# Turning rows as plain fp32 and splitting them into high and low parts on the way out of PSUM

### What is the reference?

```python
h = embed_table[ids] @ proj_up.T                     # (32, 512, 64) -> (32, 512, 192)
y = layernorm(h)
Q, K, V = y @ Wq, y @ Wk, y @ Wv                     # 6 heads, 128 wide for Q and K, 64 for V
Q, K = xpos(Q, +1), xpos(K, -1)                      # rotary with decay
scores = (Q @ K.T) * 128**-0.5 * decay_mask          # causal, no softmax
out = groupnorm(scores @ V, per head over time)
h = h + (out * silu(y @ Wg)) @ Wo
z = layernorm(h)
patch = gelu(z[:, 6:] @ fc1.T + b1) @ fc2.T + b2     # 768 wide
cls = routed_experts(z[:, :6])                       # first six tokens, two candidates each
return h + concat([cls, patch])
```

### Which lines change?

The gathered embeddings, the scaled embeddings and the second normed rows are turned by PE as plain fp32. ACT copies the turned tile into the fp32r destination, which is the high part. Then DVE subtracts the high part from the PSUM tile and writes the low part beside it. The splits ahead of the turns are gone. PE turns two pieces of the normed rows, 128 and 64 columns wide, where it turned three pieces of 128; the number of the other turns stays. The feed-forward's weights are loaded in the order that the new layout of the three chunks wants. PE gets a semaphore increment between two waits in four places of a step.

```diff
-    jobs += scores[0] + [gate(0)] + [("x2_t_ready", c, 3, BACK) for c in range(3)] + [rotary(1, 2), outs[0]]
+    jobs += scores[0] + [gate(0)] + [("x2_t_ready", c, 2, BACK) for c in (0, 1, 1)] + [rotary(1, 2), outs[0]]
...
             def turn_embeddings(b):
-                pe.wait_ge(s_embsplit, 2 * (b + 1))
+                pe.wait_ge(s_emb, 64 * (b + 1))
                 for k in range(2):
                     o = take(pe, b - 1, "emb_t_ready", k)
+                    pe.sem_inc(s_apart[pe], 1)
                     for t in (2 * k, 2 * k + 1):
-                        last = nc.tensor.transpose(o[:, (t % 2) * P:(t % 2 + 1) * P], emb_split[:, t, :].bitcast(fp32),
-                                                   ident[:, :])
+                        last = nc.tensor.transpose(o[0:R, (t % 2) * P:(t % 2 + 1) * P], emb[:, t * R:(t + 1) * R], ident[:, :])
...
             def turn_norm(b):
-                pe.wait_ge(s_normsplit, 2 * (b + 1))
+                pe.wait_ge(s_ln1, 10 * (b + 1))
                 o = take(pe, b - 1, "norm_t_ready", 0)
+                pe.sem_inc(s_apart[pe], 1)
                 for t in range(NT):
-                    last = nc.tensor.transpose(o[:, t * P:(t + 1) * P], norm_split[:, t, :].bitcast(fp32), ident[:, :])
+                    last = nc.tensor.transpose(o[0:R, t * P:(t + 1) * P], emb_norm[:, t, :], ident[:, :])
...
             def turn_x2(b):
-                pe.wait_ge(s_x2s, 2 * (b + 1))
-                for c in range(3):
+                pe.wait_ge(s_x2, NT * (b + 1))
+                for c, at in ((0, slice(0, P)), (1, slice(P, D))):
                     o = take(pe, b + 1, "x2_t_ready", c)
+                    if c:
+                        pe.sem_inc(s_apart[pe], 1)
                     for t in range(NT):
-                        last = nc.tensor.transpose(o[:, t * P:(t + 1) * P], x2_split[:, t, c * P:(c + 1) * P].bitcast(fp32),
-                                                   ident[:, :])
+                        last = nc.tensor.transpose(o[0:at.stop - at.start, t * P:(t + 1) * P], x2[:, t, at], ident[:, :])
                     last.then_inc(s_x2T, 1)
...
+            def low_embeddings(b):
+                for k in range(2):
+                    at = slice(k * 256, (k + 1) * 256)
+                    dve.wait_ge(s_embhi, 2 * b + k + 1)
+                    V.tensor_tensor(emb_t[R:2 * R, at], bank_of("emb_t_ready", k)[0:R, 0:256], emb_t[0:R, at].bitcast(fp32),
+                                    ALU.subtract).then_inc(s_embt, 1)
...
+            def low_norm(b):
+                dve.wait_ge(s_normhi, b + 1)
+                V.tensor_tensor(norm_t[R:2 * R, :], bank_of("norm_t_ready", 0)[0:R, :], norm_t[0:R, :].bitcast(fp32), ALU.subtract)\
+                    .then_inc(s_normt, 1)
...
+            def low_x2(b):
+
+                for c, rows, to in ((0, slice(0, P), (slice(0, P), 2)), (1, slice(0, D - P), (slice(D - P, P), 1))):
+                    dve.wait_ge(s_x2hi, 2 * b + c + 1)
+                    V.tensor_tensor(x2_t[to[0], to[1], :], back_bank(b, "x2_t_ready", c)[rows, :], x2_t[rows, c, :].bitcast(fp32),
+                                    ALU.subtract).then_inc(s_x2t, 1)
...
                 rotary(i, 1, 1)
-                if has_back:
-                    split_x2(b)
                 states(i, 0)
                 mask(i, 0)
                 gate_product(i, 0)
+                if has_back:
+                    low_x2(b)
                 rotary(i, 1, 2)
...
                 head_variances(i, 0)
-                if has_next:
-                    split_embeddings(i + 1)
                 states(i, 1)
                 head_factors(i, 0)
                 rotary(i, 2, 1)
                 mask(i, 1)
                 if has_next:
+                    low_embeddings(i + 1)
                     statistics_ln1(i + 1)
...
                 if has_back:
                     result(b, 0)
                 if has_next:
+                    low_norm(i + 1)
                     rotary(i + 1, 0, 0)
```

More of the change, by code:

```diff
@@ L127, in build @@
         emb = sb("emb", [P, NT * R])
-        emb_split = sb("emb_split", [P, NT, 2 * R], f32r)
         emb_norm = sb("emb_norm", [P, NT, R])
-        norm_split = sb("norm_split", [P, NT, 2 * R], f32r)
         emb_t = sb("emb_t", [P, T], f32r)
@@ L162, in build @@
         x2 = sb("x2", [P, NT, D])
-        x2_split = sb("x2_split", [P, NT, 2 * D], f32r)
         x2_t = sb("x2_t", [P, 3, T], f32r)
@@ L192, in build @@
         s_emb = sem("embeddings_gathered")
-        s_embsplit = sem("embedding_split")
+        s_embhi = sem("emb_t_high")
         s_embT = sem("embedding_transposed")
@@ L198, in build @@
         s_ln1p = sem("ln1_rstd_ready")
-        s_normsplit = sem("norm_split_ready")
+        s_normhi = sem("norm_t_high")
         s_normT = sem("norm_transposed")
@@ L231, in build @@
         s_x2 = sem("x2_ready")
-        s_x2s = sem("x2_split_ready")
+        s_x2hi = sem("x2_t_high")
         s_x2T = sem("x2_transposed")
@@ L247, in build @@
                    "x2_t_ready": s_x2t, "hidden_ready": s_hid, "gn_steps": s_gn}
-        s_apart = {nc.vector: sem("dve_went_on"), nc.gpsimd: sem("pool_went_on")}
+        s_apart = {nc.vector: sem("dve_went_on"), nc.gpsimd: sem("pool_went_on"), nc.tensor: sem("pe_went_on")}
         N_FIRST, N_CENTER, N_STAGE, N_TABLES, N_CONST = 16 * 3, 16 * 6, 16 * 2, 16 * 2, 16 * 12
@@ L372, in _ @@
             load(fc1_stage[0:D - P, F:2 * F], a["fc1_t"][P:D, :], s_const)
-            load(fc1_stage[D - P:P, F:2 * F], a["fc1_t"][0:2 * P - D, :], s_const)
-            load(fc1_stage[:, 2 * F:3 * F], a["fc1_t"][D - P:D, :], s_const)
+            load(fc1_stage[D - P:P, F:2 * F], a["fc1_t"][P:D, :], s_const)
+            load(fc1_stage[:, 2 * F:3 * F], a["fc1_t"][0:P, :], s_const)
             load(fc1_b[:, :], a["fc1_b"], s_const)
@@ L534, in emb_evac @@
                     act.wait_ge(s_embT, 2 * b + k + 1)
-                    nc.scalar.activation(emb_t[:, k * 256:(k + 1) * 256], bank_of("emb_t_ready", k)[:, 0:256],
-                                         ACT.Copy).then_inc(s_embt, 1)
+                    nc.scalar.activation(emb_t[0:R, k * 256:(k + 1) * 256], bank_of("emb_t_ready", k)[0:R, 0:256],
+                                         ACT.Copy).then_inc(s_embhi, 1)
             def keep_embeddings(i):
@@ L548, in norm_evac @@
                 act.wait_ge(s_normT, b + 1)
-                nc.scalar.activation(norm_t[:, :], bank_of("norm_t_ready", 0)[:, :], ACT.Copy).then_inc(s_normt, 1)
+                nc.scalar.activation(norm_t[0:R, :], bank_of("norm_t_ready", 0)[0:R, :], ACT.Copy).then_inc(s_normhi, 1)
             def v_evac(i, t):
@@ L595, in x2_norm @@
                     act.wait_ge(s_xc, 16 * b)
-                    act.wait_ge(s_x2s, 2 * b)
+                    act.wait_ge(s_x2T, 2 * b)
                 act.wait_ge(s_ln2, 10 * b + 10)
@@ L604, in x2_evac @@
                     act.wait_ge(s_fc1, NF * b)
-                for c in range(3):
-                    act.wait_ge(s_x2T, 3 * b + c + 1)
-                    nc.scalar.activation(x2_t[:, c, :], back_bank(b, "x2_t_ready", c)[:, :], ACT.Copy).then_inc(s_x2t, 1)
+                for c, rows in ((0, P), (1, D - P)):
+                    act.wait_ge(s_x2T, 2 * b + c + 1)
+                    nc.scalar.activation(x2_t[0:rows, c, :], back_bank(b, "x2_t_ready", c)[0:rows, :], ACT.Copy)\
+                        .then_inc(s_x2hi, 1)
             def gelu(b, m):
@@ L841, in hidden @@
                 if m == 0:
-                    pe.wait_ge(s_x2t, 3 * (b + 1))
+                    pe.wait_ge(s_x2t, 2 * (b + 1))
                 o = take(pe, b + 1, "hidden_ready", m)
@@ L1060, in normalise_embeddings @@
                 dve.wait_ge(s_ln1p, b + 1)
+                if later(b):
+                    dve.wait_ge(s_normT, b)
                 V.tensor_tensor(emb_norm[:, :, :], emb[:, :].rearrange("p (t r) -> p t r", t=NT),
                                 ln1_rstd[:, :].unsqueeze(2).broadcast_to([P, NT, R]), ALU.mult).then_inc(s_ln1, 1)
[L1063 to L1066, removed]
+            def low_norm(b):
+                dve.wait_ge(s_normhi, b + 1)
+                V.tensor_tensor(norm_t[R:2 * R, :], bank_of("norm_t_ready", 0)[0:R, :], norm_t[0:R, :].bitcast(fp32), ALU.subtract)\
+                    .then_inc(s_normt, 1)
             def rotary(i, p, t):
@@ L1245, in _ @@
             V.tensor_copy(up_cen[0:D - P, 2 * R:4 * R], hb[1][0:D - P, 0:2 * R]).then_inc(s_set_dve, 1)
-            split_embeddings(0)
+            low_embeddings(0)
             for n in range(RING):
@@ L1254, in _ @@
                     normalise_embeddings(0)
+                if n == 3:
+                    low_norm(0)
             dve.wait_ge(s_tables, N_TABLES)
@@ L1269, in _ @@
             shift_ln2(B - 1)
-            split_x2(B - 1)
+            low_x2(B - 1)
             step = [0]
```

### What did one profiled run look like?

How to read it: one execution, slowest core, us unless ns; L and a number is a source line. 1 busy time by engine, 2 the same in 40 slices (tenths; PEclk the granted TensorE clock), 3 DMA queues, 4 the chain that set the end, 5 groups by cost and what they waited for, 6 DMA issues and landing times.

```text
span 1841.7 us, 39338 instructions
## 1 busy us (share of the span) xinstructions
PE 1774.2 (96%) x13180; PEld 1583.4 (86%) x13180; DVE 1358.3 (74%) x3391; ACT 724.9 (39%) x1376; POOL 736.2 (40%) x678
## 2 busy tenths in 40 slices
PE   6799999999999999999999999999999999999988
PEld 3688889888889888888988888988888898888877
DVE  3777777777777777777777777777777777787752
ACT  0344333344433344433344443334443334444333
POOL 1444443444443444444344444344444434444310
PEclk9999999999999999999999999999999999999999
DMA  6000000000000000000000000000000000000032
GB/s 203 4 4 12 12 11 9 7 12 7 12 12 9 11 7 7 12 12 11 9 7 12 7 12 12 9 11 7 7 12 12 11 9 7 11 8 12 9 116 75
DMA packets 37460, 34.40 MB, mean 19 GB/s; under 512 B 10112, under 2 KB 33088, under 8 KB 36992
## 3 DMA queue, kind: packets, MB, share of 16 engines
q1 hardware_dynamic: 33344, 29.94, 5.4%
q0 software_dynamic: 4096, 4.20, 1.1%
HBM read 21.24 MB, written 12.88 MB: 19 GB/s over the span
## 4 chain that ended last, share of the span: by engine, by line
PE 76%; DVE 15%; ACT 4%; issue 2%; POOL 1%; DMA 1%; ACTq 0%; DVEq 0%; POOLq 0%
PE resid L858 14%; PE resid L824 7%; PE ring L788 6%; PE ring L846 5%; PE ring L800 5%; PE ring L778 5%; PE ring L735 5%; PE ring L767 4%; PE ring L736 4%; PE ring L804 3%; PE ring L848 3%; ACT x L599 3%; PE ring L835 3%; DVE x_split L1032 3%; DVE rot_c L1076 3%
## 5 line engine op out<-in xcount | busy, mean ns | idle before, releaser
L483 POOL TENSOR_TENSOR kq<-rot_c,rot_s 128x512 f32<-128x512 f32 x384 | 487.9, 1274 | 499.9 <-DVE rot_s L1078 499.9
L1076 DVE TENSOR_TENSOR rot_c<-ring,cos_t 128x512 f32<-128x512 f32 x384 | 263.7, 687 | 59.0 <-PE ring L736 57.4
L858 PE MATMUL resid<-fc,hid 128*128 128x192 f32 x1536 | 278.0, 330 | 0.0
L573 ACT ACTIVATE kq_t<-ring 128x512 f32<-128x512 f32 x384 | 203.1, 605 | 160.3 <-PE ring L767 160.3
L1078 DVE TENSOR_TENSOR rot_s<-ring,sin_t 128x512 f32<-128x512 f32 x384 | 260.7, 679 | 0.0
L858 PEld LDWEIGHTS resid<-fc,hid 128*128 128x128 f32 x1536 | 248.8, 190 | 8.1 <-issue 5.3
L613 ACT ACTIVATE hid<-ring,fc_b 128x512 f32<-128x512 f32 x192 | 132.0, 688 | 244.0 <-PE ring L848 244.0
L767 PE MATMUL ring<-ident,kq 128*128 128x128 f32 x1536 | 187.3, 276 | 2.3 <-POOL kq L483 2.3
L788 PE MATMUL ring<-kq_t 128*128 128x128 f32 x1536 | 189.2, 276 | 0.2 <-DVE state L1099 0.2
L788 PEld LDWEIGHTS ring<-kq_t 128*128 128x128 f32 x1536 | 184.1, 192 | 6.0 <-issue 0.4
L767 PEld LDWEIGHTS ring<-ident,kq 128*128 128x128 f32 x1536 | 175.4, 145 | 7.1 <-POOL kq L483 2.9
(11 more groups left out here) (133 smaller groups left out, 3011.4 us busy)
## 6 DMA issues: line engine op xcount, KB each, us to landing
out<-res SPq DMA_DIRECT2D x32, 192.0 KB, 2.0
sin_t<-in_sin_t SPq DMA_DIRECT2D x1, 3072.0 KB, 18.4
out<-res SPq DMA_DIRECT2D x32, 96.0 KB
sin_t<-in_ain_t SPq DMA_DIRECT2D x8, 384.0 KB, 6.0
out<-res SPq DMA_DIRECT2D x32, 91.5 KB
emb<-in_table,ids POOLq DMA_INDIRECT x128, 2.4
kq<-in_aout_t SPq DMA_DIRECT2D x3, 576.0 KB, 5.8
cos_t<-in_cos_t SPq DMA_DIRECT2D x1, 1536.0 KB, 11.7
```

The lines of the kernel that those rows point to most:

```text
L483: nc.gpsimd.tensor_tensor(kq[:, p, t, :, :].rearrange("p g d -> p (g d)"), rot_c[:, n % 3, :], rot_s[:, n % 3, :], ALU.add).then_inc(s_rot, 1)
L573: nc.scalar.activation(kq_t[:, p % 2, j, :], bank_of("kq_t_ready", 4 * p + j)[:, :], ACT.Copy)\
L858: last = mm(hb[t // 2][:, (t % 2) * D:(t % 2 + 1) * D], hid[:, m, t * P:(t + 1) * P], fc2[:, m, :], start=False, stop=m == NF - 1, skip_gr ...
L1076: V.tensor_tensor(rot_c[:, n % 3, :].rearrange("p (g s d) -> p g s d", g=4, s=2), src, cos_t[:, t, p, :, :].unsqueeze(2).broadcast_to([P, ...
```

### How fast was the old version?

| | before |
|---|---|
| time, median of 3 | 1843.77 us (1840.49 to 1845.45) |
| span of the profiled execution | 1841.7 us |
| PE busy | 1774.2 us (96%) |
| DVE busy | 1358.3 us (74%) |
| POOL busy | 736.2 us (40%) |
| ACT busy | 724.9 us (39%) |
| chain that ended last | PE 76%, DVE 15%, ACT 4% |
| granted TensorE clock | 0.9 or more in each of 40 slices |

### Faster or slower?

Slower: a run takes 2.6% more time than it did.

The changed kernel takes 1891.5 us (median of 4, 1884.96 to 1893.13) against 1843.5 us before (median of 4, 1840.49 to 1845.45). The ratio is 1.026, with a 95% interval of 1.024 to 1.028: slower by about 48 us. The span of the profiled execution is 1888.1 us, against 1841.7 us before, and the mean granted TensorE clock was 0.994 in both profiles.

What follows compares the result with a forecast made beforehand. PE, busy 96% of the span, was taken to set the end, so its waits count. From 1844 us, less 45 us of gains plus 84 us of losses, came 1883 us, range 1866 to 1903 us, with chance 0.90 for slower.

Steps and rivals of the forecast that it cites:

- The losses: PE's waits for two low parts held back in DVE's queue: 2.75 us a step, about 84 us over 31 and 30 steps.
- the gains: On PE, two split waits (22.8 and 6.1 us) and four turns a step (16 us) go: together about 45 us.
- The wait of the first projection of the next sequence: Low part of the scaled embeddings comes behind DVE's result addition, ending at 1009.4; projection on PE waits 1.75 us a step.
- The wait of the products for the statistics: Low part of the embeddings comes behind DVE's second mask product; PE starts near 998.2 and stands still 1.0 us a step.
- the 6.1 us that PE waited for the split of the embeddings: Ahead of the turns of the embeddings: PE no longer waits for their split, a gain of 6.1 us.
- the 22.8 us of waiting for the split of the normed rows: Ahead of the turns of the normed rows: PE no longer waits for their split, a gain of 22.8 us in all.
- Nearly all of PE's idle time in the steady steps is the wait for the splits: PE in the steady steps: nearly all its idle time is the wait for the splits that the change removes.
- four turns (0.5 us): On PE, twelve turns take 1.53 us and four of them go: 0.5 us a step, 16 us in all.
- DVE's busy time: DVE loses two long SBUF passes and gets five over PSUM: about 1 us a step less, off the path.
- No wait for the low part of the normed rows: For the low part of x2 there is enough PE work between turn and use, so no wait was expected.
- the four semaphore increments a step on PE: Added on PE, without a price in the rows; with refilling PE after a wait they widen the range upwards.

### Why was the prediction right?

The changed kernel is slower, 1891.5 us against 1843.5 us (ratio 1.026), because DVE writes two of the new low parts (PSUM tile less high part) at places of its queue where other work holds them back while PE waits for them. A slower kernel was forecast by this mechanism, at 1883 us within 1866 to 1903 us. The losses were sized well and the gains some 7 to 9 us too high, which is nearly all of the 8.5 us between forecast and result.

- **Main cause: the place of the low parts in DVE's queue.** Shown by moving them and nothing else. With the low part of the scaled embeddings ahead of the group-norm means instead of behind the result addition, the kernel took 1835.7 us; with those of the embeddings ahead of the mask products instead of behind them, 1854.5 us; with both, 1805.6 us, 86 us less than the changed kernel. In the loop alone (first to last gate product) the moves gave 52.9, 31.9 and 85.2 us, so each wait cost its own time and neither hid the other.
- **The wait of the first projection of the next sequence, forecast at 1.75 us a step.** It was read from the order of the queue and three durations of the trace before: the result addition ends 0.98 us after the projection used to start, and a pass of 0.69 us follows. That makes 1.67 us; for the other 0.08 us the forecast had no row. The stretch between the second-layer product and the projection grew from 1.90 to 3.74 us, by 1.84 us: the step held. The pass's input had been there since 974.10, and it started at 978.32, 0.03 us after the addition ahead of it. That is as the Trainium skill says on the page "PSUM — Partial Sum Buffer", section "Engine vs sequencer instructions": the queues of ScalarE, VectorE and GpSimdE are strict first-in, first-out.
- **The wait of the products for the statistics, forecast at 1.0 us a step.** The times it was read from (998.2 less 997.27) make 0.93 us. The stretch from the gate product grew from 0.23 to 1.24 us, by 1.01 us. The passes of 256 columns took 0.41 us, as estimated from one of 384. Both waits were forecast at 84 us together; in the loop they cost 85.2 us.
- **The gains, forecast at 45 us, were about 37 us.** With the losses taken out the kernel takes 36.5 us less than the kernel before in runs beside it (1842.1 us), and the spans of the two profiled executions differ by 37.8 us. Two terms were mis-sized. First, the 6.1 us that PE waited for the split of the embeddings is no cost of a step: it happened once, in the set-up, and in the loop there was no such wait; after the change PE waits there for 4.6 us in the set-up just the same. Second, of the 22.8 us of waiting for the split of the normed rows only 16.5 us fell in the loop; the rest fell at the turns of the last sequence, where 4.6 us came back as a wait for ACT. So of the 12.4 us that the forecast had outside the loop, the spans show 2.7 us.
- **"Nearly all of PE's idle time in the steady steps is the wait for the splits" was too much.** Between 244 and 1700 us PE stood idle for 22.4 us, and 14.4 us of that was this wait, all of it for the normed rows; 6.5 us was a wait for DVE's gate product. The forecast's sum did not use the sentence, and it stayed unharmed.
- **The gain in the loop was larger than its terms.** The stretch from the second gate matmul over PE's turns to the next projection became 1.40 us shorter in one step and 1.38 us in three others (2.41 to 1.03 us), where the idle time (0.54 us) and four turns (0.5 us) make 1.04 us. The turns start 0.70 us sooner behind the gate matmul, and from their first start to the projection it is 0.70 us less. The profile counts idle time only from the end of the matmul before, and matmuls overlap, so the wait cost more than its 0.54 us; how much of the rest is refilling PE no run separates. Over 31 steps 1.40 us make 43 us, but with the change to the normed rows alone the loop gained 36.6 us, because two other waits of PE grew there: that for DVE ahead of the group-norm variance product from 2.0 to 7.7 us, and that for POOL's rotary sum from 1.9 to 3.1 us. Neither was foreseen.
- **The change to the embeddings by itself brought nothing.** The number of turns stays and each takes 276 to 277 ns as before, and DVE's two passes over PSUM (2 x 0.41 us) are not shorter than its two over SBUF (0.29 and 0.43 us). DVE's busy time fell by 35.4 us in all, about 1 us a step as forecast; what it lost were two long passes and four short ones, which the forecast did not name. With the change to the normed rows alone the kernel took 1806.0 us, with all of it and the low parts well placed 1805.6 us.
- **No wait for the low part of the normed rows, as forecast.** PE waited 1.4 us for it in the whole execution, and none of that in the loop.
- **Open:** the four semaphore increments a step on PE were not tried by themselves. The kernel with all four and the one with only one of them are 1.5 us apart in the time of the loop, so three increments a step and the rest of the change to the embeddings together cost no more than that.

### What carries over to other kernels?

Moving a step behind a transpose puts a short pass of another engine between the producer and the user. What it costs is hardly its length (0.69 us) but what stands ahead of it in that engine's queue: look in the timeline for the instruction in front, what that one waits for, and whether the engine was idle earlier with the input at hand. What an engine needs soon goes ahead of work that itself waits for that engine. And before idle time of a group is divided by the number of steps, see how often it happened and where.

### What did the runs show of the hardware that was not expected?

In the kernel before, the cast that made the high part of the normed rows took longer when an addition ran on POOL. The timeline of a step, and of the last sequence, where POOL was idle:

```profile
977.21 1.27 POOL L483 TENSOR_TENSOR kq<-rot_c,rot_s 128x512 f32<-128x512 f32 x1 [0.63 <-DVE rot_s L1078]
977.36 1.53 DVE L1032 CAST x_split<-x 128x768 fp32r<-128x768 f32 x1 [0.23 <-ACT x L599]
```

```profile
1790.92 0.56 DVE L1032 CAST x_split<-x 128x768 fp32r<-128x768 f32 x1 [1.86 <-ACT x L599]
```

The same cast takes 0.56 us alone and 1.53 us when it starts 0.15 us after an addition on POOL, and it then ends 0.41 us after POOL does. A small product in the same trace (128 rows of one element), whose two inputs lie in SBUF and which takes 0.16 us otherwise, shows it more sharply, and it ends within 0.01 us of POOL:

```profile
988.18 1.28 POOL L483 TENSOR_TENSOR kq<-rot_c,rot_s 128x512 f32<-128x512 f32 x1 [0.95 <-DVE rot_s L1078]
988.33 1.14 DVE L1129 TENSOR_TENSOR gn_ma<-gn_d 128x1 f32<-128x1 f32 x1
```

A rotary product, with one input in PSUM, kept its duration beside POOL:

```profile
963.21 2.50 POOL L483 TENSOR_TENSOR kq<-rot_c,rot_s 128x512 f32<-128x512 f32 x2 [1.82 <-DVE rot_s L1078]
963.65 0.67 DVE L1078 TENSOR_TENSOR rot_s<-ring,sin_t 128x512 f32<-128x512 f32 x1
```

The cast and the small product read as if DVE were held until POOL had finished. By the Trainium skill, page "SBUF — State Buffer", section "Who interferes with whom", VectorE shares one of its two pairs of SBUF ports with GpSimd, and whoever issues first holds it for the whole instruction; a cast can want that pair (in a two-port mode), and so does an instruction with two SBUF inputs against a GpSimd instruction that reads SBUF, but not one with a single SBUF input outside those modes. The rows agree with that in kind; the cast ends 0.15 us sooner than POOL's end and its own 0.56 us would make, and that is not explained. So about 1 us of the split that PE waited for 0.54 us in that step was probably this hold-up. The two passes that replaced the cast and its subtraction read PSUM and take 0.68 us each, between 682 and 692 ns in all 64. That the hold-up was what made PE wait was not tried by itself.
